# Another interleaving of two transformer units on each engine of an eight-core kernel

## The chip, the cores and the metric

The kernel runs on the eight cores of one Trainium2 chip. Every core runs the same program on its own two sequences of the batch of 16; the cores exchange nothing. The metric is the device time in microseconds (us) of the slowest core.

## The reference, cut to what matters

```python
# first part, "attn": gated delta-rule mixer of hidden_states (16, 256, 128), norm, @ Wo
# second part, "ffn": DEPTH = 6 layers on the same rows, two sub-layers each, with residuals
def attn_layer(x, Wqkv, qs, ksc, Wo):          # HEADS 16, DIM_HEAD 64, WINDOW 32
    q, k, v = split(x @ Wqkv)                   # 128 -> 3 * 1024
    q, k = l2norm(q) * qs, l2norm(k) * ksc
    q, k = rotate(q) , rotate(k)                # rotary, cos/sin tables with a scale
    sim = q_window @ k_window.T * 8             # 32 queries see 64 keys
    out = softmax(mask(sim)) @ v_window
    return out @ Wo
def ffn_layer(x, g, bln, W1, b1, W2, b2):
    xn = (x - mean) / sqrt(var + 1e-5) * g + bln
    a, gate = split(xn @ W1 + b1)               # 341 wide each
    return a * gelu(gate) @ W2 + b2
```

The change touches the second part alone (and the end of the mixer that the kernel has folded into its first unit).

## The kernel before, in words

`local_transformer` (from L884 on) has 12 **units**, unit u being layer u // 2 of the core's sequence u % 2. `pipeline(body)` (L957) writes out 13 **passes**: pass k calls `body(x, y)` with x = unit k and y = unit k - 1, and each engine has its own `body`, a plain list of steps. So the order of work on an engine is written out by hand: it takes the steps strictly in that order, each step waits for the semaphores that it needs (`need`), and a step that waits holds up all that stand behind it on its engine. A step whose unit is not `there` does nothing.

The steps of a unit, in the order of its data:

- ACT `high_half` (L1187) and DVE `low_half` (L1407) split the 256 columns of the state in two parts; PE `query_key` c = 0..7 and `value` n = 0..3 (both by L1703, three 128x512 matmuls each, into two banks in turn) project them.
- ACT `square` (L1195) and DVE `rotate` (L1421, L1427) read the bank, POOL `add` (L1074) joins the two products, DVE `sum_squares` (L1435), `floors` (L1444), ACT `roots` (L1286, L1288) and DVE `polish` (L1448 to L1452) make the norm in three groups (c = 0..3, 4..5, 6..7), POOL `scale` (L1084) applies it in one of four slots of `qk`.
- PE `turn_qk` (L1741) transposes, ACT (DVE for c = 4) `turned_out` (L1204, L1533) empties the one bank for that, ahead of the next `turn_qk`.
- ACT `mask_scores` (L1261) writes the mask in one of two score banks, PE `score` k = 0..3 (L1762, 64 small matmuls each) adds the scores, DVE `top` (L1474) and `shift` (L1483), ACT `exp` (L1223), DVE `total` (L1492, L1495) and POOL `norm` (L1093) make the softmax. `score(x, 2)` and `score(x, 3)` need all eight `turned_out`.
- PE `turn_probs` (L1776), ACT `probs_out` (L1231), PE `weigh` (L1792), ACT `heads_taken` (L1240), PE `turn_heads` (L1809), ACT `heads_out` (L1249), each on one bank, and PE `join_heads` (L1819), 16 matmuls.
- DVE `attended` (L1503), PE `mean` (L1827), DVE `centre` (L1510), ACT `square_centred` (L1270), PE `variance` (L1835), DVE `floor_variance` (L1517), ACT `norm_root` (L1295, L1298), DVE `polish_norm`, PE `spread` (L1844), DVE `deviate` (L1524), ACT `affine` (L1277), PE `ffn_in` (L1858), ACT `gelu` (L1307, with a table load at L1370 before and at L1379 after), DVE `hidden` (L1545), PE `ffn_out` (L1868), DVE `layer_out` (L1554).

In pass k the first steps of x (projection to the first two probabilities) run beside the last ones of y (from `exp(y, 2)` to `layer_out(y)`).

Once per layer the weights of the next one are made ready: SP loads them into `stage` (L1011), ACT `next_weights` n = 0..5 makes the high part (L141) and DVE `next_weights` the low part (L145) for `turns(x)`, x being a layer's second unit, and POOL `next_rotation` scales the tables (L136, two instructions). SP's own `body` (L1035) is not changed; it waits for the last low part (`conv_lo`) and for `rot_ready` before it loads the next `stage`, and puts the values of x through DRAM into `vw_first` or `vw_last` (`window`, L1031). In unit 0 POOL also does `mix` and `sum_mix`, ACT `exp_gate` and `square_mix`, DVE `gate_logits`, `gate_probs`, `norm_mix`, `turn_mix`, `add_mixer`, the end of the mixer; in unit 1 POOL clears `vw_last` (`zero_values`, L132).

## Time and profile before

| | us |
|---|---|
| median of 3 runs | 659.14 |
| lowest, highest | 658.03, 659.84 |
| span of the profiled execution, slowest core (2) | 657.8 |
| spans of the eight cores | 642.8 to 657.8 |
| PE, DVE, ACT, POOL busy on core 2 | 528.1, 505.1, 383.6, 329.1 |

The span runs from the first to the last instruction of a core. The profile gives the profiled execution's time as this span alone; it is 1.3 us below the median of the runs, which also count what lies around it, and within 0.3 us of the fastest. Its first 103 us are the mixer; the passes of the transformer follow, and the last unit drains from about 635 us on. Pass k is read here from its `join_heads` to that of pass k + 1: that of pass 7 starts at 422.3 us, of pass 8 at 466.1, of pass 9 at 508.4, of pass 10 at 551.4 and of pass 11 at 590.2.

### The profile page before, as it was taken

To read this page: it belongs to the slowest core of one execution; us is meant where nothing else is said; L and a number is where in the kernel's file an instruction comes from. 1 tells how busy PE (TensorE), PEld (TensorE's weight loads), DVE (VectorE), ACT (ScalarE), POOL (GpSimd) and SP (SyncE) were. 2 spreads that over 40 slices of the span, in tenths; PEclk is the share of its full clock that TensorE was granted. 3 is DMA by queue.
4 is the path that set the end of the run, shared out by engine and by line. 5 is a ranking of instruction groups with operands and counts; after the bars stand their busy time and mean duration, and the time that the engine had idled before them with its cause. 6 is when DMAs were issued, how large, how long until landed. Compare 5 with 4: busy or idle time off the path is not lost.

```text
span 657.8 us, 18768 instructions; the slowest of 8 cores (642.8 to 657.8 us)
## 1 busy us (share of the span) xinstructions
PE 528.1 (80%) x7564; PEld 415.8 (63%) x7564; DVE 505.1 (77%) x1036; ACT 383.6 (58%) x762; POOL 329.1 (50%) x300
## 2 busy tenths in 40 slices
PE   0982545599889889798798997969989889898775
PEld 0772522378677667677676776757768767677553
DVE  2499856878798888887779987898877898887412
ACT  2331333357756877566567766776676766866342
POOL 3070504756847556456356564573555647566110
PEclk9965556678779998698997999998998879998697
DMA  7740005330424713228424065240560321713200
GB/s 167 210 126 7 4 1 173 88 98 2 125 62 135 188 54 105 67 63 192 106 72 114 2 209 151 69 116 4 173 185 33 94 62 52 181 57 102 61 1 8
DMA packets 25382, 61.14 MB, mean 93 GB/s; under 512 B 3920, under 2 KB 7248, under 8 KB 24528
## 3 DMA queue, kind: packets, MB, share of 16 engines
q1 hardware_dynamic: 25296, 59.95, 33.5%
q8 instruction: 60, 0.98, 0.7%
q14 instruction: 26, 0.21, 0.1%
HBM read 47.09 MB, written 12.85 MB: 91 GB/s over the span
## 4 chain that ended last, share of the span: by engine, by line
PE 52%; DVE 16%; issue 8%; ACT 6%; POOL 3%; ACTq 0%; DVEq 0%; POOLq 0%
PE bank L1703 14%; PE bank L1792 7%; PE bank L1819 6%; PE bank L1762 5%; PE bank L1776 4%; PE bank L1741 4%; PE bank L1809 4%; PE bank L1868 3%; PE bank L1858 2%; DVE rot_a L1421 2%; ACT bank L1261 2%; DVE rot_b L1427 2%; DVE ss L1444 2%; POOL pr L1093 2%; DVE rstd_t L1450 1%
## 5 line engine op out<-in xcount | busy, mean ns | idle before, releaser
L1074 POOL TENSOR_TENSOR qk<-rot_a,rot_b 128x512 f32<-128x512 f32 x96 | 126.5, 1322 | 60.2 <-DVE rot_b L1427 37.5
L1084 POOL TENSOR_TENSOR qk<-qk,rn 128x512 f32<-128x512 f32 x96 | 103.8, 1091 | 61.8 <-DVE rn L1452 60.8
L1093 POOL TENSOR_TENSOR pr<-pr,prec 128x512 f32<-128x512 f32 x48 | 50.1, 1043 | 103.4 <-DVE prec L1495 103.4
L1195 ACT ACTIVATE sq<-bank 128x512 f32<-128x512 f32 x96 | 57.1, 594 | 48.1 <-DVE rot_b L1427 45.1
L1703 PE MATMUL bank<-w_hi,xs_hi 128*128 128x512 f32 x144 | 73.6, 511 | 12.8 <-ACT sq L1195 9.8
L1762 PE MATMUL bank<-kT,qT 64*32 64x64 f32 x3072 | 63.0, 239 | 26.0 <-ACT bank L1261 16.7
L1762 PEld LDWEIGHTS bank<-kT,qT 64*32 64x32 f32 x3072 | 54.1, 121 | 41.4 <-issue 39.9
L1421 DVE TENSOR_TENSOR rot_a<-bank,rot 128x512 f32<-128x512 f32 x96 | 65.5, 682 | 9.5 <-PE bank L1703 7.5
L1741 PE MATMUL bank<-ident,qk 128*128 128x128 f32 x384 | 67.0, 303 | 4.5 <-POOL qk L1084 3.4
L1427 DVE TENSOR_TENSOR rot_b<-bank,rot 128x512 f32<-128x512 f32 x96 | 65.2, 679 | 0.0
L1435 DVE TENSOR_REDUCE ss<-sq 128x8 f32<-128x512 f32 x96 | 62.7, 677 | 0.9
L1703 PE MATMUL bank<-w_lo,xs_hi 128*128 128x512 f32 x144 | 62.5, 434 | 0.0
L1703 PE MATMUL bank<-w_hi,xs_lo 128*128 128x512 f32 x144 | 62.3, 432 | 0.0
L1741 PEld LDWEIGHTS bank<-ident,qk 128*128 128x128 f32 x384 | 49.4, 154 | 20.1 <-issue 8.6
L1474 DVE TENSOR_REDUCE negmax<-bank 128x8 f32<-128x512 f32 x48 | 32.9, 686 | 16.9 <-PE bank L1762 16.7
L1703 PEld LDWEIGHTS bank<-w_hi,xs_hi 128*128 128x128 f32 x144 | 30.2, 210 | 24.7 <-ACT sq L1195 11.1
L1819 PE MATMUL bank<-oT,wb 128*128 128x256 f32 x192 | 44.3, 385 | 0.7 <-ACT oT L1249 0.7
L1858 PE MATMUL bank<-xn,wb 128*128 128x256 f32 x144 | 41.1, 415 | 1.1 <-ACT xn L1277 1.1
L1261 ACT ACTIVATE bank<-mask 128x512 f32<-128x512 bf16 x46 | 27.8, 604 | 24.0 <-DVE pr L1483 15.0
L1819 PEld LDWEIGHTS bank<-oT,wb 128*128 128x128 f32 x192 | 36.2, 192 | 7.4 <-ACT oT L1249 2.7
L1231 ACT ACTIVATE pT<-bank 128x512 f32<-128x512 f32 x48 | 28.7, 599 | 20.7 <-PE bank L1776 20.1
L1240 ACT ACTIVATE o_tok<-bank 128x512 f32<-128x512 f32 x48 | 28.5, 595 | 17.2 <-PE bank L1792 16.5
(216 smaller groups left out, 1136.9 us busy)
## 6 DMA issues: line engine op xcount, KB each, us to landing
value_scratch<-v SPq DMA_DIRECT2D x24, 512.0 KB, 3.2
stage<-in_wqkv SPq DMA_DIRECT2D x6, 1536.0 KB, 8.6
vw_first<-value_scratch SPq DMA_DIRECT2D x36, 256.0 KB, 5.0
vw_last<-value_scratch SPq DMA_DIRECT2D x36, 256.0 KB, 4.9
d_band<-in_band SPq DMA_DIRECT2D x8, 512.0 KB, 6.6
wb<-in_wb_all SPq DMA_DIRECT2D x6, 576.0 KB, 5.6
wb<-in_wb_all SPq DMA_DIRECT2D x6, 512.0 KB, 4.5
vw_first<-value_scratch SPq DMA_DIRECT2D x12, 192.0 KB, 3.8
```

Of the source, the lines that this page charges most:

```text
L1074: nc.gpsimd.tensor_tensor(qk[:, c % QK_SLOTS, :], rot_a[:, c % 2, :], rot_b[:, c % 2, :], ALU.add)\
L1084: nc.gpsimd.tensor_tensor(y, y, rn[:, x.q, 8 * c:8 * c + 8].unsqueeze(2).to_broadcast([P, 8, DH]), ALU.mult).then_inc(S["scaled"], 1)
L1093: nc.gpsimd.tensor_tensor(y, y, prec[:, k % 2, :].unsqueeze(2).to_broadcast([P, NPAIR, KEYS]), ALU.mult).then_inc(S["normed"], 1)
L1195: nc.scalar.activation(sq[:, c % 2, :], ps_proj[c % 2][:, :], ACT.Square).then_inc(S["squared"], 1)
L1421: nc.vector.tensor_tensor(rot_a[:, c % 2, :].rearrange("p (h d) -> p h d", h=8), ps_proj[c % 2][:, :].rearrange("p (h d) -> p h d", h=8), ...
L1427: nc.vector.tensor_tensor(rot_b[:, c % 2, :].rearrange("p (h a d) -> p h a d", h=8, a=2), swapped, sin, ALU.mult).then_inc(S["rotated"], 1)
L1435: nc.vector.tensor_reduce(ss[:, 8 * c:8 * c + 8], sq[:, c % 2, :].rearrange("p (h d) -> p h d", h=8), AX.X, ALU.add).then_inc(S["summed"], 1)
L1703: mm = nc.tensor.matmul(out[:, :], x[:, q, half * P:(half + 1) * P], w[:, cols:cols + CK], start=n == 0, stop=n == 2)
L1741: mm = nc.tensor.transpose(ps_turn[:, i * P:(i + 1) * P], qk[:, c % QK_SLOTS, i * P:(i + 1) * P], ident[:, :])
L1762: mm = nc.tensor.matmul(bank[w * WIN:(w + 1) * WIN, h * KEYS:(h + 1) * KEYS], qT[rows, x.q, h, q0:q0 + WIN], kT[rows, x.q, h, q0:q0 + KEYS ...
L1819: mm = nc.tensor.matmul(ps_c[:, 0:L], wo[:, c, :], oT[:, c, :], start=c == 0, stop=c == NPAIR - 1)
L1858: mm = nc.tensor.matmul(bank[:, i * L:(i + 1) * L], w1[:, g, c, :], xn[:, :], start=i == 0, stop=True, skip_group_check=True)
```

## The change

It moves steps within the four lists of POOL, ACT, DVE and PE. No step is added or taken away (the two table loads of ACT become functions of their own). Steps that stood at the end of `body` for x now stand at the head for y, or the reverse; as the passes are written out one after another, that alone changes nothing. On POOL `next_rotation` is called for x in place of y, that is one unit earlier.

```diff
--- before.py
+++ after.py
@@ -1124,40 +1124,40 @@
                     .then_inc(S["mixed"], 1)
 
             def body(x, y):
+                scale(y, 2)
+                add(y, 5)
+                zero_values(y, 5)
+                scale(y, 3)
                 scale(y, 4)
                 scale(y, 5)
                 add(y, 6)
+                zero_values(y, 6)
+                zero_values(y, 7)
                 scale(y, 6)
                 add(y, 7)
-                next_rotation(y)
+                mix(x, 0)
                 scale(y, 7)
+                next_rotation(x)
+                mix(x, 1)
                 norm(y, 0)
                 norm(y, 1)
+                mix(x, 2)
                 norm(y, 2)
+                mix(x, 3)
+                sum_mix(x)
+                zero_values(x, 0)
                 add(x, 0)
-                mix(x, 0)
-                mix(x, 1)
                 norm(y, 3)
                 add(x, 1)
-                mix(x, 2)
-                mix(x, 3)
                 add(x, 2)
-                sum_mix(x)
                 add(x, 3)
-                zero_values(x, 0)
+                zero_values(x, 1)
+                zero_values(x, 2)
+                zero_values(x, 3)
                 scale(x, 0)
-                zero_values(x, 1)
                 scale(x, 1)
-                zero_values(x, 2)
+                zero_values(x, 4)
                 add(x, 4)
-                zero_values(x, 3)
-                scale(x, 2)
-                zero_values(x, 4)
-                add(x, 5)
-                zero_values(x, 5)
-                scale(x, 3)
-                zero_values(x, 6)
-                zero_values(x, 7)
 
             pipeline(body)
 
@@ -1297,6 +1297,16 @@
                 need(act, S["rstd_spread"], x.u)
                 nc.scalar.activation(rstd[:, :], var_log[:, :], ACT.Exp, scale=-0.5).then_inc(S["var_rooted"], 1)
 
+            def gelu_table(x):
+
+                if x.there:
+                    nc.scalar.preload_act_table_set(GELU_TABLE)
+
+            def exp_table(x):
+
+                if x.there:
+                    nc.scalar.preload_act_table_set(EXP_LN_TABLE)
+
             def gelu(x, c):
 
                 if not x.there:
@@ -1322,67 +1332,65 @@
                 nc.scalar.activation(tail.squares, tail.mixed, ACT.Square).then_inc(S["mixed_sq"], 1)
 
             def body(x, y):
+                mask_scores(y, 3)
+                exp(y, 1)
+                high_half(x)
                 probs_out(y, 0)
-                high_half(x)
-                exp_gate(x)
-                next_weights(y, 5)
                 exp(y, 2)
                 heads_taken(y, 0)
                 probs_out(y, 1)
+                next_weights(y, 5)
                 heads_out(y, 0)
+                exp_gate(x)
                 exp(y, 3)
+                heads_taken(y, 1)
                 square(x, 0)
-                heads_taken(y, 1)
                 probs_out(y, 2)
+                heads_out(y, 1)
                 square(x, 1)
-                heads_out(y, 1)
                 heads_taken(y, 2)
                 probs_out(y, 3)
                 square(x, 2)
+                square_mix(x)
                 heads_out(y, 2)
+                heads_taken(y, 3)
                 square(x, 3)
-                heads_taken(y, 3)
                 value_out(x, 0)
                 value_out(x, 1)
+                heads_out(y, 3)
                 roots(x, 0)
-                heads_out(y, 3)
-                next_weights(x, 0)
                 square(x, 4)
                 square(x, 5)
-                square_mix(x)
+                next_weights(x, 0)
+                turned_out(x, 0)
                 next_weights(x, 1)
-                turned_out(x, 0)
+                square_centred(y)
+                roots(x, 1)
                 next_weights(x, 2)
-                square_centred(y)
                 turned_out(x, 1)
+                square(x, 6)
                 norm_root(y)
-                roots(x, 1)
-                square(x, 6)
-                next_weights(x, 3)
                 turned_out(x, 2)
                 square(x, 7)
+                turned_out(x, 3)
+                next_weights(x, 3)
                 affine(y)
-                turned_out(x, 3)
                 value_out(x, 2)
                 value_out(x, 3)
                 roots(x, 2)
-                if y.there:
-                    nc.scalar.preload_act_table_set(GELU_TABLE)
+                gelu_table(y)
                 gelu(y, 0)
                 gelu(y, 1)
                 gelu(y, 2)
                 mask_scores(x, 0)
                 turned_out(x, 5)
+                mask_scores(x, 1)
+                exp_table(y)
+                turned_out(x, 6)
+                exp(x, 0)
+                mask_scores(x, 2)
+                turned_out(x, 7)
                 next_weights(x, 4)
-                mask_scores(x, 1)
-                if y.there:
-                    nc.scalar.preload_act_table_set(EXP_LN_TABLE)
-                turned_out(x, 6)
-                mask_scores(x, 2)
-                exp(x, 0)
-                turned_out(x, 7)
-                mask_scores(x, 3)
-                exp(x, 1)
 
             act.wait_ge(S["prepared"], f.PREPARED + 1)
             pipeline(body)
@@ -1634,63 +1642,63 @@
                     .then_inc(S["mixer_done"], 1)
 
             def body(x, y):
+                gate_logits(x)
+                total(y, 1)
+                gate_probs(x)
                 shift(y, 2)
+                top(y, 3)
                 low_half(x)
-                gate_logits(x)
-                top(y, 3)
                 total(y, 2)
                 shift(y, 3)
                 rotate(x, 0)
+                next_weights(y, 5)
                 total(y, 3)
                 rotate(x, 1)
-                gate_probs(x)
+                sum_squares(x, 0)
                 rotate(x, 2)
-                sum_squares(x, 0)
                 sum_squares(x, 1)
                 rotate(x, 3)
-                next_weights(y, 5)
                 sum_squares(x, 2)
                 sum_squares(x, 3)
+                norm_mix(x)
                 floors(x, 0)
+                rotate(x, 4)
                 polish(x, 0)
-                rotate(x, 4)
                 rotate(x, 5)
                 sum_squares(x, 4)
+                sum_squares(x, 5)
+                floors(x, 1)
+                turn_mix(x)
                 attended(y)
-                sum_squares(x, 5)
-                norm_mix(x)
                 centre(y)
                 rotate(x, 6)
                 floor_variance(y)
-                floors(x, 1)
+                rotate(x, 7)
                 polish_norm(y)
-                rotate(x, 7)
+                polish(x, 1)
                 deviate(y)
-                polish(x, 1)
                 sum_squares(x, 6)
-                turn_mix(x)
                 sum_squares(x, 7)
                 floors(x, 2)
+                next_weights(x, 0)
                 turned_out(x, 4)
-                polish(x, 2)
-                next_weights(x, 0)
                 next_weights(x, 1)
                 next_weights(x, 2)
+                polish(x, 2)
+                next_weights(x, 3)
                 hidden(y, 0)
                 hidden(y, 1)
-                next_weights(x, 3)
+                add_mixer(x)
                 hidden(y, 2)
                 top(x, 0)
                 shift(x, 0)
-                next_weights(x, 4)
                 top(x, 1)
                 total(x, 0)
-                add_mixer(x)
                 shift(x, 1)
                 layer_out(y)
+                next_weights(x, 4)
+                top(x, 2)
                 out_add(y)
-                top(x, 2)
-                total(x, 1)
 
             dve.wait_ge(S["loaded_const"], 48)
             pipeline(body)
@@ -1896,47 +1904,47 @@
                 query_key(x, 0)
                 turn_heads(y, 0)
                 weigh(y, 1)
+                turn_probs(y, 2)
                 query_key(x, 1)
-                turn_probs(y, 2)
+                turn_heads(y, 1)
                 query_key(x, 2)
-                turn_heads(y, 1)
                 weigh(y, 2)
                 turn_probs(y, 3)
                 query_key(x, 3)
                 turn_heads(y, 2)
                 weigh(y, 3)
                 value(x, 0)
+                turn_heads(y, 3)
                 value(x, 1)
-                turn_heads(y, 3)
                 query_key(x, 4)
                 query_key(x, 5)
                 join_heads(y)
                 turn_qk(x, 0)
-                query_key(x, 6)
                 mean(y)
                 turn_qk(x, 1)
+                query_key(x, 6)
+                variance(y)
                 query_key(x, 7)
-                variance(y)
                 turn_qk(x, 2)
-                spread(y)
                 value(x, 2)
                 turn_qk(x, 3)
+                spread(y)
                 value(x, 3)
                 ffn_in(y, 0)
+                project_mix(x)
                 turn_qk(x, 4)
-                project_mix(x)
                 ffn_in(y, 1)
                 turn_qk(x, 5)
                 ffn_in(y, 2)
                 score(x, 0)
                 turn_qk(x, 6)
                 score(x, 1)
+                ffn_out(y)
                 turn_qk(x, 7)
-                ffn_out(y)
+                score(x, 2)
                 turn_output(y)
-                score(x, 2)
+                score(x, 3)
                 turn_probs(x, 0)
-                score(x, 3)
                 weigh(x, 0)
                 turn_probs(x, 1)
 
```

## Rows read from the trace of the kernel before

**Rows 1.** Page, part 4: shares of the chain that ended last, by engine.

```profile
PE 52%; DVE 16%; issue 8%; ACT 6%; POOL 3%; ACTq 0%; DVEq 0%; POOLq 0%
```

**Rows 2.** Busy by stretch: us; PE, PEld, DVE, ACT, POOL busy; clock; DMA share; GB/s.

```profile
508.40:551.40 43.00, 38.98 (x530) 31.03 (x529) 38.49 (x74) 30.95 (x61) 25.83 (x23) 0.88 0.26 70
551.40:590.20 38.80, 34.71 (x529) 27.64 (x529) 33.23 (x68) 27.78 (x55) 22.33 (x21) 1.00 0.43 112
```

**Rows 3.** The same columns for parts of passes 10, 7 and 9.

```profile
570.70:578.20 7.50, 6.25 (x177) 5.07 (x178) 6.91 (x13) 4.51 (x10) 2.08 (x2) 1.00 0.77 182
578.20:590.20 12.00, 12.00 (x148) 9.54 (x147) 10.12 (x22) 9.98 (x20) 7.19 (x7) 1.00 0.04 13
...
445.90:453.90 8.00, 7.73 (x177) 6.08 (x178) 6.16 (x12) 4.12 (x8) 2.08 (x2) 0.76 0.01 4
453.90:466.10 12.20, 12.13 (x148) 9.45 (x147) 11.18 (x24) 9.85 (x20) 7.50 (x6) 1.00 0.16 46
...
530.80:542.80 12.00, 11.72 (x227) 9.12 (x224) 10.84 (x21) 7.72 (x15) 3.77 (x4) 0.82 0.02 3
```

**Rows 4.** Waits of PE, 161 to 635 us: us in total, times, longest.

```profile
PE bank L1844 <- DVE rstd L1452: 16.8, 11, 1.6
PE bank L1762 <- ACT bank L1261: 16.7, 15, 1.9
PE bank L1792 <- issue: 8.8, 4, 3.0
PE bank L1762 <- issue: 8.6, 5, 3.0
```

**Rows 5.** Timeline of PE in pass 10: start, duration, idle time before and releaser.

```profile
567.98 1.10 PE L1762 MATMUL bank<-kT,qT 64*32 64x64 f32 x64 [1.30 <-ACT bank L1261]
...
570.89 0.63 PE L1741 MATMUL bank<-ident,qk 128*128 128x128 f32 x4 [0.20 <-ACT qT L1204]
571.35 1.46 PE L1868 MATMUL bank<-gate,wb 128*128 128x256 f32 x6
...
576.81 1.08 PE L1792 MATMUL bank<-vw_first,pT 128*32 128x128 f32 x31 [0.99 <-issue]
```

**Rows 6.** Timeline of PE in passes 7 and 9, the second scores.

```profile
442.05 0.94 PE L1762 MATMUL bank<-kT,qT 64*32 64x64 f32 x50 [1.29 <-ACT bank L1261]
445.23 0.65 PE L1762 MATMUL bank<-kT,qT 64*32 64x64 f32 x14 [2.25 <-issue]
...
528.89 1.93 PE L1762 MATMUL bank<-kT,qT 64*32 64x64 f32 x64 [1.79 <-ACT bank L1261]
```

**Rows 7.** Timeline of DVE and POOL in pass 7, conversions and rotation.

```profile
436.99 3.83 DVE L145 TENSOR_TENSOR w_lo<-stage,w_hi 128x512 fp32r<-128x512 f32 x3
...
444.26 0.68 DVE L145 TENSOR_TENSOR w_lo<-stage,w_hi 128x512 fp32r<-128x512 f32 x1
...
440.23 1.85 POOL L136 TENSOR_TENSOR rot<-rot_base,stage 128x256 f32<-128x256 f32 x2
442.04 1.49 POOL L1084 TENSOR_TENSOR qk<-qk,rn 128x512 f32<-128x512 f32 x1
```

**Rows 8.** Timeline of PE and ACT in the drain, a turn and its answer.

```profile
624.84 1.12 PE L1776 MATMUL bank<-ident,pr 128*128 128x128 f32 x4
...
626.00 0.60 ACT L1231 ACTIVATE pT<-bank 128x512 f32<-128x512 f32 x1 [0.42 <-PE bank L1776]
...
626.74 1.27 PE L1792 MATMUL bank<-vw_last,pT 128*32 128x128 f32 x32
```

**Rows 9.** Timeline in pass 0 and pass 11: mixing, a late projection, the output turned.

```profile
108.69 2.10 POOL L1112 TENSOR_TENSOR vw_last<-vw_last,g_probs 128x512 f32<-128x512 f32 x2 [1.65 <-DVE g_probs L1606]
...
130.97 0.79 PE L1703 MATMUL bank<-w_hi,xs_hi 128*128 128x512 f32 x1 [4.73 <-ACT sq L1195]
...
617.28 1.01 PE L1881 MATMUL bank<-ident,state 64*128 64x64 f32 x4 [1.10 <-DVE state L1554]
```

**Rows 10.** Page, part 3: the queue that brings instructions to PE.

```profile
q8 instruction: 60, 0.98, 0.7%
```

## Prediction, made before the result was known

> **What bounds the kernel now.** I read the views from coarse to fine. First the shares of the chain that ended last [rows 1]: PE holds 52% of it, DVE 16%, and 8% is "issue", time in which PE waited for nothing that the profile shows. So PE is the first suspect, but not alone. Next the busy time by stretch, pass by pass [rows 2]. The quickest pass, 10, takes 38.8 us with PE busy 34.71; pass 9 takes 43.0 with DVE busy 38.49, as it converts the next layer's weights. The clock column says more: 1.00 in pass 10, 0.88 in pass 9.
>
> Then I cut passes in three. The front reaches from `join_heads` to the end of `score(x, 1)`, the turn from there to the next `query_key(x, 0)`, the back from there to the next join. In the back PE is busy 12.00 of 12.00 us [rows 3]: there only PE counts, and PE's work is unchanged. In the turn it is busy 6.25 of 7.5. The waits of PE [rows 4] name what is left: 16.8 us ahead of `spread` (11 times), 16.7 ahead of scores for their mask (15 times), and 8.8 + 8.6 us of "issue" inside the small matmuls of `weigh` and `score`. All of that lies in front and turn. The first two are waits on the order of ACT and DVE, which this change can move.
>
> **Front, odd passes.** In pass 7 `score(x, 1)` waits 1.29 us for its mask, in pass 9 1.79 [rows 6]. The mask waits for `hidden(y, 1)`, and that stands behind three weight conversions on DVE, 3.83 us beside busy POOL, where one alone takes 0.68 [rows 7]. After the change two of them stand ahead of `polish(x, 2)`, for which POOL must wait, so that POOL is quiet beside them: I count 2 x (3.83 / 3 - 0.68) = 1.2 us saved. The fourth conversion moves ahead of `hidden(y, 0)`, +0.7. POOL's rotation (1.85 us, ahead of the last `scale` [rows 7]) goes one unit earlier, ahead of `norm(y, 0)`, where POOL waits anyway; as the last `turn_qk` stood just behind `score(x, 1)`, that frees 0.5 at most, and I take 0.2. `floors(x, 2)` has fewer steps before it, so the table load and the first mask come some 0.3 earlier. Sum 1.2 - 0.7 + 0.2 + 0.3 = 1.0 us gained. Bounds: a gain of 1.79, the longest such wait, or a loss of 0.7, if the conversions are no quicker. Five passes (1, 3, 5, 7, 9): **-5.0**.
>
> **Front, the six other passes.** `mean(y)` loses its cover, `query_key(x, 6)`: it now waits for DVE's `attended` behind one `turn_qk`. On the other side the wait ahead of `spread` shrinks, as `value(x, 2)` and a `turn_qk` now stand before it. `norm_root(y)` moves back behind `roots(x, 1)` and `square(x, 6)` on ACT, which eats that gain again. What is left is that the first score comes a little earlier; it waits 1.30 us in pass 10 [rows 5]. I take 0.2 of it. Bounds: the whole 1.30 gained, or 0.8 lost, the answer priced next, if nothing covers it ahead of `mean`. **-1.2** for six.
>
> **The turn.** Here the new order is worse. Before, `ffn_out` (1.46 us [rows 5]) lay between `turn_qk(x, 7)` and `score(x, 2)`, which needs what ACT takes out of that turn; now the two follow each other. And `score(x, 3)` lay between `turn_probs(x, 0)` and `weigh(x, 0)`; now nothing does. The drain shows such an answer uncovered [rows 8]: the turn ends at 624.84 + 1.12 = 625.96, ACT copies from 626.00 to 626.60, `weigh` starts at 626.74: 0.78 us. Twice that is 1.56. Against it, the short waits for the last `turn_qk` (0.20 [rows 5]) and before `turn_probs(x, 1)` go. DVE gates the next projection too, through `low_half`, now behind `top(y, 3)`; it comes about as late as PE's new order. I take +0.85 a pass; bounds 0 and 1.56.
>
> Some of this falls into a hole that is there. Passes 2, 4, 6 and 10 stop for "issue" at `weigh(x, 0)`, 0.99 us in pass 10 [rows 5], 8.8 in all [rows 4]. If that stop ends when PE's next block of instructions is in, it ends at the same moment though PE arrives later. So I charge seven passes of eleven: 7 x 0.85 = **+6.0**. The trace's instruction queue brings 0.98 MB in 60 packets [rows 10], 16.3 KB each, and the stops end at no engine's work, which fits.
>
> The Trainium skill, "Runtime: NRT & Kernel Launch", section "Instruction fetch mechanics", agrees with that size (blocks of 16 KiB) but calls the cost of crossing a block "mostly hidden". By that rule the new waits would fall into no hole; the rows of stops speak against it here.
>
> **The back.** `turn_heads(y, 3)` and `value(x, 1)` change places, `turn_probs(y, 2)` and `query_key(x, 1)` too; DVE's conversion n = 5 comes some steps earlier, and SP's load of `stage`, which waits for it, with it. PE is the bound there and its work is the same: 0. Cover: DVE is busy 10.12 of 12.0 us there in pass 10 and 11.18 of 12.2 in pass 7 [rows 3], which has the conversion, and if a conversion makes a `rotate` late it costs up to its own 0.68, in five passes. `window` and both other loads of SP stand where they stood.
>
> **The clock.** Score matmuls take 1.10 us at the higher level (2.4 GHz) and 1.93 at the lower (1.2 GHz) [rows 5, 6]. The turn of pass 9 took 12.0 us at clock 0.82 where that of pass 7 took 8.0 [rows 3]. Three turns of the trace are like that, of passes 3, 5 and 9, all odd, all after PE had stood idle ahead of `score(x, 1)` (1.79 us in pass 9). With that idle time halved I count one fewer: **-4.0**. Bounds: all three gone, -12; or two more, +8, since the two new waits fall in just this stretch.
>
> **Once each.** In pass 0 `low_half` and `query_key` wait for `gate_probs`, and POOL does all four `mix` (2.10 us for two [rows 9]) and `sum_mix` before `add(x, 0)`, which holds up `rotate(x, 2)`; but `norm_mix` no longer stands before `rotate(x, 6)`, for which PE waited 4.73 us [rows 9]. I take +0.7, bounds -4 and +4. In pass 11 `turn_output` moves behind `score(x, 2)`, which hides its wait of 1.10 [rows 9]: **-1.0**. `zero_values` goes into POOL's idle time: 0; uncovered it is some microseconds of POOL, of which PE saw little.
>
> **Sum.** -5.0 - 1.2 + 6.0 + 0 - 4.0 + 0.7 - 1.0 = -4.5 us, on a profiled span of 657.8: 653.3. The median of the runs stands 1.3 above that span, so the forecast is 659.14 - 4.5 = **654.6 us**. The mechanism in one line: less waiting in the front, more in the turn, and the clock decides by how much they differ.
>
> **Rivals.**
>
> *The turn decides (slower).* The two uncovered answers, at `score(x, 2)` and `weigh(x, 0)`, thin out PE's work just where it is thinnest, and turns that ran at the higher clock fall to the lower one. Without the clock term the sum is -0.5. With two more low turns it is -0.5 + 8.0 = +7.5: 666.6 us. It decides as soon as one more turn is low than before. For it: PE is only 6.25 busy of 7.5 us there already. Against it: the two waits are short beside the 1.3 to 1.8 us that go.
>
> *No hole for the new waits (same).* The stops of "issue" are not shortened, by whatever they are made: all eleven passes pay, 11 x 0.85 = 9.4 in place of 6.0. The sum becomes -1.1: 658.0 us. This is also what the skill's rule, above, would give. The same number stands for a change that mostly reorders steps which nobody waits for.
>
> *The clock stays up (much faster).* If the front's idle time made all three low turns, all three go: -0.5 - 12.0 = -12.5, 646.6 us. For it: all three are odd passes. Against it: pass 7 had 1.29 and 2.25 us idle there [rows 6] and its turn still took 8.0.
>
> **How the numbers follow.** Chances: forecast 0.38, much faster 0.12, same 0.18, slower 0.32. A measurement of this kernel tells about 0.3%, 2 us, from no change; so faster 0.50, same 0.18, slower 0.32. The likeliest case's own range is 648 to 657, from its front term (-8.9 to +3.5 in five passes) and its turn. The range for all reaches to the faster rival and some 3.5 below, for a back and a start that gain, and to the slower rival and 1.5 above it: 643 to 668.
>
> **What the new profile would show.** Right: the wait ahead of `score(x, 1)` in odd passes under 1 us and odd fronts about 1 us shorter; a new idle time of PE of 0.7 to 0.8 us ahead of `score(x, 2)` and of `weigh(x, 0)`, released by ACT, in at least six passes, and turns of 8.3 us or more where the clock is 1.00 and no stop falls; a shorter stop of "issue" where there is one; backs of 12.0; a wait of PE ahead of `mean`, a shorter one ahead of `spread`. Wrong: the turns as quick as before, or odd fronts no shorter, or backs longer than 12.5 us because DVE's conversion makes a `rotate` late. If low-clock turns number four or more, the slower rival holds; if none, the faster.

## The result, and the profile after

The kernel after the change takes 666.0 us (median of 6 runs), against 658.74 for the kernel before beside it: a ratio of 1.009, interval 1.005 to 1.013. It is slower by 0.9%, where 654.6 us and "faster" were forecast. The time lies inside the range and on the figure of the rival "The turn decides" (666.6). Medians here are of all executions of a kernel, while ratios leave out the slow ones (one half of the chip behind the other at a lower clock, or over 1.5% above the quickest), so the two can differ by 1 or 2 us, and the profiled executions of experiments 6, 7 and 8 are such slow ones.

The profiled execution took 666.11 us; its slowest core, core 2, has a span of 664.3. The shares of the chain that ended last:

```profile
PE 49%; DVE 13%; issue 8%; ACT 7%; POOL 6%; ACTq 0%; POOLq 0%; DVEq 0%
```

and the spans of its quickest and slowest core:

```profile
core 1: 644.3 us, clock 0.896
core 2: 664.3 us, clock 0.864
```

Against [rows 1], PE and DVE have less of the chain, ACT and POOL more. The cores are 20.0 us apart, and the metric takes the slowest.

The waits of PE, from 161 to 641 us of core 2 (total us, times, longest), to be held against [rows 4]:

```profile
PE bank L1770 <- ACT bank L1261: 11.9, 11, 1.4
PE bank L1770 <- issue: 10.5, 5, 3.1
PE bank L1800 <- ACT pT L1231: 7.6, 11, 0.7
PE bank L1770 <- ACT kT L1204: 7.6, 11, 0.7
PE bank L1835 <- DVE state L1511: 7.4, 11, 1.2
PE bank L1866 <- ACT xn L1277: 5.4, 11, 0.6
```

The numbers of PE's lines have grown by 8. The mask wait (16.7 before) is 11.9, and the wait ahead of `spread` (16.8) is gone. In their place are four that before did not have: ahead of `mean` (7.4), ahead of `ffn_in` (5.4), and, in all eleven passes, ahead of `score(x, 2)` and `weigh(x, 0)` (7.6 each, 0.69 us a time). The two big waits of before made 33.5 us, the five on engines here make 39.9: idle time has moved more than it has changed, and 15.2 of it now lie in the turn. Counted whole, over passes 1 to 10 and all cores, PE is idle for 4.9 us a pass before and 4.8 after.

Stretches of core 2, with the columns of [rows 2]: turn and back of pass 8, the front of pass 9, and the turn of pass 4.

```profile
493.90:501.20 7.30, 5.93 (x178) 4.94 (x178) 6.38 (x13) 4.46 (x10) 2.09 (x2) 1.00 0.74 181
501.20:513.40 12.20, 12.20 (x147) 9.28 (x146) 10.20 (x20) 9.94 (x20) 7.19 (x6) 1.00 0.01 1
513.40:533.20 19.80, 17.05 (x208) 13.00 (x206) 17.13 (x40) 15.34 (x32) 13.03 (x12) 1.00 0.50 140
318.20:330.20 12.00, 10.63 (x179) 8.53 (x179) 7.02 (x14) 3.96 (x8) 2.79 (x3) 0.50 0.28 74
```

And two turns of the kernel before, of passes 9 and 4, on the same core, cut where the first projection starts:

```profile
530.80:539.10 8.30, 8.03 (x182) 6.40 (x179) 7.21 (x14) 5.22 (x10) 2.08 (x2) 0.74 0.01 3
314.20:320.60 6.40, 5.98 (x179) 4.93 (x179) 6.18 (x12) 4.30 (x9) 2.08 (x2) 1.00 0.60 131
```

The back is still PE's alone. A turn at clock 1.00 and without a stop takes 7.3 us; at 0.50, the lower level of 1.2 GHz, it takes 12.0. Pass 4, an even one, had the full clock before.

PE in the turns of passes 4 and 8, each after `ffn_out` or from it on:

```profile
322.56 3.25 PE L1770 MATMUL bank<-kT,qT 64*32 64x64 f32 x128 [0.69 <-ACT kT L1204]
325.74 1.11 PE L1784 MATMUL bank<-ident,pr 128*128 128x128 f32 x4
327.54 1.93 PE L1800 MATMUL bank<-vw_first,pT 128*32 128x128 f32 x32 [0.69 <-ACT pT L1231]
...
493.83 1.56 PE L1876 MATMUL bank<-gate,wb 128*128 128x256 f32 x6
495.23 0.60 PE L1749 MATMUL bank<-ident,qk 128*128 128x128 f32 x4
495.87 0.60 ACT L1204 ACTIVATE kT<-bank 128x512 f32<-128x512 f32 x1 [0.90 <-PE bank L1749]
496.52 2.03 PE L1770 MATMUL bank<-kT,qT 64*32 64x64 f32 x128 [0.69 <-ACT kT L1204]
498.48 0.66 PE L1784 MATMUL bank<-ident,pr 128*128 128x128 f32 x4
499.18 0.60 ACT L1231 ACTIVATE pT<-bank 128x512 f32<-128x512 f32 x1 [1.37 <-PE bank L1784]
499.83 1.08 PE L1800 MATMUL bank<-vw_first,pT 128*32 128x128 f32 x32 [0.69 <-ACT pT L1231]
```

PE turns, ACT copies for 0.60 us, PE goes on: the answer is uncovered twice, and costs 0.69 us each time at either clock. In [rows 5] `ffn_out` and `score(x, 3)` lay over both.

DVE's first three conversions in pass 9 (start, duration, number of instructions at the end):

```profile
526.80 0.68 DVE L145 TENSOR_TENSOR w_lo<-stage,w_hi 128x512 fp32r<-128x512 f32 x1
527.41 0.68 DVE L1541 COPY qT<-bank 128x512 f32<-128x512 f32 x1
528.01 1.27 DVE L145 TENSOR_TENSOR w_lo<-stage,w_hi 128x512 fp32r<-128x512 f32 x2
```

POOL stands idle from 526.86 to 529.87 us, waiting for `polish(x, 2)`, and the last two take 1.27 us together, where three beside a busy POOL took 3.83 [rows 7]. PE after them, at `score(x, 0)` and `score(x, 1)`:

```profile
530.54 1.10 PE L1770 MATMUL bank<-kT,qT 64*32 64x64 f32 x64 [0.81 <-ACT bank L1261]
531.57 0.66 PE L1749 MATMUL bank<-ident,qk 128*128 128x128 f32 x4
532.15 1.10 PE L1770 MATMUL bank<-kT,qT 64*32 64x64 f32 x64
```

The second scores (532.15) wait for nothing, where they waited 1.79 us for their mask before [rows 6]; the first ones wait 0.81.

Over the eight cores of both profiled executions, the mean of each part, worked out from each core's timeline (joins, ends of `score(x, 1)`, first projections; passes 1 to 10, that is ten turns on each of eight cores, 40 odd and 40 even):

| us | before | after |
|---|---|---|
| first `join_heads` at | 161.9 | 163.8 |
| front, odd passes | 22.70 | 19.98 |
| front, even passes | 19.58 | 20.08 |
| turn, odd / even | 8.43 / 8.29 | 8.99 / 9.57 |
| back, odd / even | 12.19 / 12.72 | 12.52 / 12.74 |
| pass 11 | 45.2 | 44.3 |
| turns at clock 0.97 or more, of 80: number, mean | 29, 7.52 | 35, 8.05 |
| other turns: number, mean | 51, 8.83 | 45, 10.23 |
| of these odd / even | 40 / 11 | 16 / 29 |
| their mean, odd / even | 8.43 / 10.31 | 10.09 / 10.32 |
| PE idle in the turn, odd / even | 0.53 / 1.83 | 2.04 / 2.15 |
| the rest of the turn, odd / even | 7.89 / 6.46 | 6.95 / 7.43 |

Odd fronts give 13.6 us; the turns take 9.2, even fronts 2.5, backs 1.7, the start 1.9; pass 11 gives 0.9. That is about +1 us in these two executions. The last rows say what the pooled ones hide: turns below the full clock moved from odd to even passes. Before, every odd turn of every core was one of them; after, 16 of 40 are, but 29 even ones in place of 11. An even turn of that kind takes the same 10.3 us before and after. Over the timed runs the mean of the cores rose from some 649.8 to 653.5 us, by 4, and the slowest core by 7: the standard deviation over the cores of a run rose from 4.4 to 6.4 us. Turns of the changed kernel lie between 7.2 and 12.6 us, and which cores have the long ones differs.

### The profile page after: what moved, and what is told of

It is laid out like the page before. It is cut to its first block, busy times and chain, and to the rows that moved or that the text cites. A ratio compares the mean times of both kernels' runs of the same rounds, so it can differ in the third digit from the quotient of the medians.

```text
span 664.3 us, 18767 instructions; the slowest of 8 cores (644.3 to 664.3 us)
## 1 busy us (share of the span) xinstructions
PE 528.0 (79%) x7564; PEld 405.1 (61%) x7564; DVE 472.6 (71%) x1036; ACT 381.5 (57%) x762; POOL 324.7 (49%) x300
## 4 chain that ended last, share of the span: by engine, by line
PE 49%; DVE 13%; issue 8%; ACT 7%; POOL 6%; ACTq 0%; POOLq 0%; DVEq 0%
PE bank L1711 12%; PE bank L1770 9%; PE bank L1800 8%; PE bank L1784 5%; PE bank L1749 4%; PE bank L1876 4%; PE bank L1817 3%; DVE rot_a L1429 3%; POOL qk L1074 3%; DVE ss L1443 3%; DVE rot_b L1435 2%; DVE ss L1452 2%; POOL qk L1084 2%; ACT sq L1195 1%; ACT gate L1317 1%
## 5 line engine op out<-in xcount | busy, mean ns | idle before, releaser
L1084 POOL TENSOR_TENSOR qk<-qk,rn 128x512 f32<-128x512 f32 x96 | 101.7, 1070 | 77.6 <-DVE rn L1460 75.9
L1770 PE MATMUL bank<-kT,qT 64*32 64x64 f32 x3072 | 60.7, 240 | 30.9 <-ACT bank L1261 12.2
L1711 PE MATMUL bank<-w_hi,xs_hi 128*128 128x512 f32 x144 | 72.7, 505 | 13.7 <-ACT sq L1195 8.3
L1770 PEld LDWEIGHTS bank<-kT,qT 64*32 64x32 f32 x3072 | 52.7, 120 | 42.1 <-issue 30.2
L1443 DVE TENSOR_REDUCE ss<-sq 128x8 f32<-128x512 f32 x96 | 64.1, 679 | 7.1 <-ACT sq L1195 6.2
L1749 PE MATMUL bank<-ident,qk 128*128 128x128 f32 x384 | 61.8, 285 | 8.1 <-POOL qk L1084 3.2
L1749 PEld LDWEIGHTS bank<-ident,qk 128*128 128x128 f32 x384 | 46.8, 146 | 27.4 <-issue 14.8
L1711 PE MATMUL bank<-w_hi,xs_lo 128*128 128x512 f32 x144 | 59.8, 415 | 0.0
L1711 PE MATMUL bank<-w_lo,xs_hi 128*128 128x512 f32 x144 | 59.6, 414 | 0.0
L1491 DVE TENSOR_TENSOR pr<-bank,negmax 128x512 f32<-128x512 f32 x48 | 32.5, 678 | 21.2 <-PE bank L1784 20.6
L1204 ACT ACTIVATE kT<-bank 128x512 f32<-128x512 f32 x48 | 28.6, 596 | 32.5 <-PE bank L1749 32.3
L1240 ACT ACTIVATE o_tok<-bank 128x512 f32<-128x512 f32 x48 | 28.7, 598 | 20.0 <-PE bank L1800 19.9
```

The costliest lines, as they stand in the source:

```text
L1084: nc.gpsimd.tensor_tensor(y, y, rn[:, x.q, 8 * c:8 * c + 8].unsqueeze(2).to_broadcast([P, 8, DH]), ALU.mult).then_inc(S["scaled"], 1)
L1443: nc.vector.tensor_reduce(ss[:, 8 * c:8 * c + 8], sq[:, c % 2, :].rearrange("p (h d) -> p h d", h=8), AX.X, ALU.add).then_inc(S["summed"], 1)
L1711: mm = nc.tensor.matmul(out[:, :], x[:, q, half * P:(half + 1) * P], w[:, cols:cols + CK], start=n == 0, stop=n == 2)
L1749: mm = nc.tensor.transpose(ps_turn[:, i * P:(i + 1) * P], qk[:, c % QK_SLOTS, i * P:(i + 1) * P], ident[:, :])
L1770: mm = nc.tensor.matmul(bank[w * WIN:(w + 1) * WIN, h * KEYS:(h + 1) * KEYS], qT[rows, x.q, h, q0:q0 + WIN], kT[rows, x.q, h, q0:q0 + KEYS ...
```

## The experiments

All ratios are to the kernel before, timed on the same chip beside each (659.47 us for experiments 1, 4, 7 and 8, 657.74 for 2, 3 and 9, 660.23 for 5, 6 and 10). A step back from "after" is read against after's 1.009.

**1. The turn as before.** The change, with PE's turn in the order of before:

```diff
                 score(x, 1)
-                ffn_out(y)
                 turn_qk(x, 7)
-                score(x, 2)
+                ffn_out(y)
                 turn_output(y)
-                score(x, 3)
+                score(x, 2)
                 turn_probs(x, 0)
+                score(x, 3)
                 weigh(x, 0)
```

> The changed order, but PE takes the steps from turn_qk(x, 7) to turn_probs(x, 1) in the order of before: ffn_out lies again between turn_qk(x, 7) and score(x, 2), and score(x, 3) between turn_probs(x, 0) and weigh(x, 0). Theory 'the two uncovered answers': both waits of PE for ACT, 0.69 us each in every pass of the changed kernel, vanish, the turn at full clock falls from 7.2 us to 6.6 or less, fewer turns run at the lower clock, and as the odd fronts keep their gain (22.7 us before, 20.0 after, mean of the cores) the slowest core comes to 648 to 657 us. Rival 'the turn is held by DVE' (low_half behind top(y, 3), the waits only stand where PE would wait for the projection's input instead): a new wait of 0.6 us or more ahead of query_key(x, 0) and no more than 3 us gained, 662 to 666. Rival 'the start': unchanged at 664 to 668, with the first join still some 2 us later than before.

Measured: 652.3 us, ratio 0.986 (0.981 to 0.991). That is 2.3% less than after: 13.7 us from one median to the other, about 15 by the two ratios, of which this one rests on three executions. So the rest of the change is a gain of 1.4%, and the two exchanges of PE turn it into a loss. Pass 7 of its core 1, with both answers covered again:

```profile
433.89 0.66 PE L1749 MATMUL bank<-ident,qk 128*128 128x128 f32 x4 [0.51 <-POOL qk L1084]
434.38 1.46 PE L1876 MATMUL bank<-gate,wb 128*128 128x256 f32 x6
435.77 1.10 PE L1770 MATMUL bank<-kT,qT 64*32 64x64 f32 x64
436.80 0.66 PE L1784 MATMUL bank<-ident,pr 128*128 128x128 f32 x4
437.39 1.10 PE L1770 MATMUL bank<-kT,qT 64*32 64x64 f32 x64
438.42 1.08 PE L1800 MATMUL bank<-vw_last,pT 128*32 128x128 f32 x32
```

Neither score nor `weigh` waits; `turn_qk(x, 7)`, in its old place just behind `score(x, 1)`, waits 0.51 us for POOL. Of 80 turns 37 have the full clock, at 7.45 us (after: 35 at 8.05), and 43 not, at 9.17 (after: 45 at 10.23). Their number is the same; each kind is shorter. PE's idle time in the turn falls from 2.04 to 1.48 us in odd passes and from 2.15 to 1.28 in even ones, so part of the 1.38 us given back returns as other waits. Of the 43 low turns 26 are even, so with the exchanges undone most of the low turns of even passes stay.

**2. The two exchanges alone,** on the kernel before:

```diff
                 score(x, 1)
-                turn_qk(x, 7)
                 ffn_out(y)
-                turn_output(y)
+                turn_qk(x, 7)
                 score(x, 2)
-                turn_probs(x, 0)
+                turn_output(y)
                 score(x, 3)
+                turn_probs(x, 0)
                 weigh(x, 0)
```

> The kernel before, with the two swaps of PE alone (ffn_out(y) ahead of turn_qk(x, 7); score(x, 3) ahead of turn_probs(x, 0)). Theory 'the two uncovered answers': turns grow by 0.8 us at full clock and by more at the lower clock, 9 to 14 us in all, 668 to 673. Rival 'they hurt only with the new orders of ACT and DVE' (mask and exponential of the second scores behind turned_out(x, 7), low_half behind top(y, 3)): 4 us or less, 659 to 663.

Measured: 670.44 us, 1.020 (1.015 to 1.025): 12.7 us, from the other side the same price. Its waits of PE, core 0:

```profile
PE bank L1770 <- ACT bank L1261: 17.5, 17, 2.1
PE bank L1852 <- DVE rstd L1460: 16.9, 11, 1.7
PE bank L1770 <- ACT kT L1204: 7.9, 11, 1.0
PE bank L1800 <- ACT pT L1231: 6.2, 9, 0.7
```

The old waits for the mask and ahead of `spread` stand as in [rows 4], and both answers come on top. The mean turn grows by 1.2 us in odd passes and 0.9 in even ones; 63 of 80 turns are below the full clock (before: 51), 38 odd ones and 25 even ones (before: 40 and 11).

**3. Each exchange by itself.** After, with only `turn_qk(x, 7)` ahead of `ffn_out` again:

```diff
                 score(x, 1)
-                ffn_out(y)
                 turn_qk(x, 7)
+                ffn_out(y)
                 score(x, 2)
```

> The changed order with one swap undone on PE: turn_qk(x, 7) again ahead of ffn_out(y), score(x, 3) still ahead of turn_probs(x, 0). The wait ahead of score(x, 2) goes (0.69 us a pass), the one ahead of weigh(x, 0) stays. If both waits cost alike, about half of what both swaps together gave back (13.7 us from the changed kernel's 666.0): 658 to 661. If the wait ahead of weigh(x, 0) is the one that costs, because what stands behind it also carries the next pass: 662 to 666.

Measured: 652.87 us, 0.990 (0.985 to 0.995), 1.9% below after. And after, with only `turn_probs(x, 0)` ahead of `score(x, 3)` again:

```diff
                 turn_output(y)
-                score(x, 3)
                 turn_probs(x, 0)
+                score(x, 3)
                 weigh(x, 0)
```

> The changed order with the other swap undone on PE: score(x, 3) again between turn_probs(x, 0) and weigh(x, 0), ffn_out(y) still ahead of turn_qk(x, 7). The wait ahead of weigh(x, 0) goes, the one ahead of score(x, 2) stays. If both cost alike: 658 to 661. If this is the one that costs: 652 to 656.

Measured: 658.6 us, 1.000 (0.996 to 1.005), 0.9% below after. Two waits of the same 0.69 us are worth 1.9% and 0.9%; the intervals of these two runs do not meet, so the first is the dearer one. Both together gave 2.3%, which the intervals do not tell from the sum of 2.8. Why the one ahead of `score(x, 2)` costs more no run tells.

**4. The once-only steps as before** (`gate_logits`, `gate_probs`, `norm_mix`, `turn_mix`, `add_mixer`, `mix`, `sum_mix`, `zero_values`, `exp_gate`, `square_mix`, `project_mix`). The core of the edit, on POOL:

```diff
                 norm(y, 2)
-                mix(x, 3)
-                sum_mix(x)
-                zero_values(x, 0)
                 add(x, 0)
+                mix(x, 0)
+                mix(x, 1)
```

> The changed order, but the steps that exist once (gate_logits, gate_probs, norm_mix, turn_mix, add_mixer on DVE, mix, sum_mix, zero_values on POOL, exp_gate, square_mix on ACT) stand where they stood before. Theory 'the start': mixing ahead of add(x, 0) costs PE two waits of 5.1 us each ahead of the first projections; with it undone the first join comes 2 us earlier in the mean of the cores (163.8 to 162 us) and the slowest core is 2 to 4 us quicker, 662 to 664. Rival 'the start is a wash' (the waits of 5.1 us replace one of 4.7 and three of 1.3 to 2.3): within 1 us of the changed kernel, 665 to 667.

Measured: 669.74 us, 1.017 (1.013 to 1.020): not faster than after (1.005 to 1.013), rather slower. In its profile the start until the first join takes 2.4 us more than in after, and the front of pass 1 has 23.3 us where after has 19.7. The theory that the start had lost the time falls. The longer front of pass 1 comes from the fills, as the next experiment shows.

**5. `zero_values` as before,** in a single execution. After, with the eight fills of POOL where before had them:

```diff
                 scale(y, 2)
+                zero_values(y, 4)
                 add(y, 5)
...
                 scale(y, 3)
+                zero_values(y, 6)
+                zero_values(y, 7)
                 scale(y, 4)
```

> The changed order with POOL's eight zero_values where they stood before (behind add(x, 3), scale(x, 0), scale(x, 1), add(x, 4) and so on). Looked at is the front of pass 1 alone, which took 23.8 us before and 19.7 after in the mean of the cores. If the clearing of vw_last held up the scales: 22.5 to 23.8 us again. If the front of pass 1 gained by the weights, as the other odd ones: 19.5 to 20.5. The forecast counted nothing for these steps.

Measured: a single run of 665.86 us, which alone tells nothing at this size. But the front of pass 1 takes 23.2 to 23.3 us on every core, against 19.7 in after. PE there, on its core 1, with the two waits that after has not:

```profile
176.60 0.66 PE L1749 MATMUL bank<-ident,qk 128*128 128x128 f32 x4 [1.82 <-POOL qk L1084]
...
182.85 0.63 PE L1749 MATMUL bank<-ident,qk 128*128 128x128 f32 x4 [1.47 <-DVE qT L1541]
```

In after, on the same core, neither turn waits (172.96 and 177.75 us). Fills of 0.95 us ahead of a `scale` put that off, and PE's turn waits for it: a fill of POOL starts at 174.60, the `scale` behind it at 175.51, PE's turn at 176.60. So in the changed order the place of `zero_values` is worth 3.5 us, once. In the kernel before, with the fills in the old place, PE waited only 0.46 us for POOL in that front and mostly for its masks, so not all of the 3.5 can be booked as a gain against before.

**6. `next_weights` as before** on ACT and DVE, all else of the change kept. On DVE:

```diff
                 floors(x, 2)
-                next_weights(x, 0)
                 turned_out(x, 4)
+                polish(x, 2)
+                next_weights(x, 0)
                 next_weights(x, 1)
                 next_weights(x, 2)
-                polish(x, 2)
-                next_weights(x, 3)
                 hidden(y, 0)
                 hidden(y, 1)
+                next_weights(x, 3)
```

> The changed order with next_weights on ACT and DVE where they stood before; everything else as changed, the rotation too. Theory 'the weights hold the odd fronts': odd fronts rise from 20.0 us to 21.8 or more, with a wait ahead of score(x, 1) of 1.3 to 1.9 us again; slowest core 670 to 676 us. Rival 'the other steps of the front did it': odd fronts at 20 to 20.8, 664 to 668.

Measured: 678.14 us, 1.036 (1.027 to 1.045), 2.6% above after. Odd fronts take 23.41 us on the mean of the cores (after: 19.98), with a mask wait of 2.21 (both scores) and a new one of 1.09 ahead of `variance`, which waits for ACT's `square_centred`, now behind three conversions. Two conversions of DVE in its pass 5, and POOL beside them:

```profile
356.36 1.75 DVE L145 TENSOR_TENSOR w_lo<-stage,w_hi 128x512 fp32r<-128x512 f32 x1
...
361.20 0.68 DVE L145 TENSOR_TENSOR w_lo<-stage,w_hi 128x512 fp32r<-128x512 f32 x1
```

```profile
355.85 1.71 POOL L1074 TENSOR_TENSOR qk<-rot_a,rot_b 128x512 f32<-128x512 f32 x1
...
363.39 1.04 POOL L1093 TENSOR_TENSOR pr<-pr,prec 128x512 f32<-128x512 f32 x1 [4.37 <-DVE prec L1503]
```

The same operation takes 1.75 us while POOL works and 0.68 while it is idle (359.0 to 363.4), and POOL's own instruction beside the slow one took 1.71 where the mean of its 96 is 1.31 in after. This is the price on which the front term was built, and it is real: in all 40 odd fronts of before the second to fourth conversions took 1.53, 1.76 and 1.10 us, in after 0.71, 0.68 and 0.68. The experiment moves ACT's conversions too, and the new wait ahead of `variance` is theirs, so its 3.4 us a front are not the price of DVE's alone.

**7. Weights and rotation alone,** on the kernel before. The edit on DVE, beside the like on ACT and that of experiment 8 on POOL:

```diff
                 floors(x, 2)
-                turned_out(x, 4)
-                polish(x, 2)
                 next_weights(x, 0)
+                turned_out(x, 4)
                 next_weights(x, 1)
                 next_weights(x, 2)
+                polish(x, 2)
+                next_weights(x, 3)
                 hidden(y, 0)
                 hidden(y, 1)
-                next_weights(x, 3)
```

> The kernel before, with three things of the change alone: POOL's next_rotation one unit earlier, and the next_weights of ACT and of DVE where the change has them. Theory 'the weights hold the odd fronts': odd fronts fall from 22.7 us to 20 to 21 in the mean of the cores, even ones stay at 19.5, turns as before, so 5 x 2 = 10 us, 647 to 651 us for the slowest core. Rival 'the gain of the odd fronts comes from the other steps of ACT and DVE' (turned_out(x, 5) and the masks, hidden): odd fronts above 22 us and 656 to 660.

Measured: 658.22 us, 0.997 (0.993 to 1.001): not told from no change. Odd fronts fell only to 21.85 us on the mean: to 19.9 and 20.2 in passes 5 and 9, but in passes 3 and 7 they took 23.3 and 23.1, with 2.5 and 2.8 us of "issue". Waits of PE on its core 7:

```profile
PE bank L1770 <- issue: 17.8, 8, 4.1
PE bank L1770 <- ACT bank L1261: 9.1, 11, 1.3
```

The mask wait went from 16.7 to 9.1, and the stops inside `score` from 8.6 [rows 4] to 17.8. The time is the rival's, but the fronts lie between the two theories, and the rival's cause is not shown either: what one wait gave back, a stop that ends at no engine's work took. Though DVE's conversions ran nearly as quick as in after (0.98, 0.68 and 0.68 us), they gave 0.85 of the 2.72 us that odd fronts lost under the whole change.

**8. The rotation alone,** on the kernel before:

```diff
                 add(y, 7)
-                next_rotation(y)
                 scale(y, 7)
+                next_rotation(x)
                 norm(y, 0)
```

> The kernel before, with POOL's next_rotation one unit earlier and nothing else. If the rotation (1.85 us ahead of the last scale) holds up the last turn_qk of odd passes: up to 0.5 us in each of five, 656 to 658 us. If that wait is covered: 658 to 660, no difference that can be told.

Measured: 662.14 us, 1.004 (1.000 to 1.008), odd fronts 22.82: no gain from it.

**9. `mean` covered, the turn as before.** Experiment 1, and in PE's front two projections again ahead of `mean` and of `variance`:

```diff
                 join_heads(y)
                 turn_qk(x, 0)
+                query_key(x, 6)
                 mean(y)
                 turn_qk(x, 1)
-                query_key(x, 6)
+                query_key(x, 7)
                 variance(y)
-                query_key(x, 7)
                 turn_qk(x, 2)
```

> As e1_turn_back, and on PE query_key(x, 6) stands again ahead of mean(y), and query_key(x, 7) ahead of variance(y), while value(x, 2) and a turn_qk stay ahead of spread(y). If the 0.6 to 0.7 us that PE waits ahead of mean(y) in each pass lies on the path, it goes and the fronts fall from 20.0 to 19.4 us: 6 to 7 us in eleven passes, 645 to 648 us. If the time only comes back ahead of ffn_in (which waits 0.5 us for ACT's affine) or of query_key, since DVE and ACT set that chain: 651 to 654, as e1_turn_back.

Measured: 641.32 us, 0.975 (0.969 to 0.981). It is the quickest of all, 2.5% under before and 3.3% under after. Front and turn of pass 4 on its core 0:

```profile
290.80:309.40 18.60, 17.04 (x207) 13.05 (x205) 13.88 (x36) 13.17 (x28) 13.91 (x14) 1.00 0.50 137
309.40:315.90 6.50, 6.03 (x182) 4.96 (x179) 6.19 (x13) 4.66 (x10) 2.72 (x3) 1.00 1.01 244
```

and the start of that front on PE:

```profile
294.64 0.48 PE L1711 MATMUL bank<-w_hi,xs_hi 128*128 128x512 f32 x1
...
295.50 0.70 PE L1835 MATMUL bank<-state,mean_w 128*128 128x256 f32 x2
```

The projection lies where PE had waited, and `mean` starts at once. Every even front is 18.6 us on all eight cores (before 19.58, after 20.08 on the mean), and 46 of 80 turns have the full clock; of the others only 14 are even. Against experiment 1 the kernel is quicker by 11 us by the medians and 7 by the ratios, where 6 to 7 were expected. But even fronts fell by 1.5 us instead of 0.6 (from 20.09), while of the odd ones those of passes 5 and 9 fell by 1.0 and those of passes 3 and 7 grew. How much each of the two projections gives was not separated. Stops of "issue" have become its largest idle time (12.5 + 10.0 us on core 0, inside `score` and `weigh`).

**10. One step further:** on experiment 9, ACT's `turned_out(x, 1)` ahead of `roots(x, 1)`, since there a turn of PE waits for it, 0.55 us or so a pass:

```diff
                 square_centred(y)
-                roots(x, 1)
-                next_weights(x, 2)
                 turned_out(x, 1)
                 square(x, 6)
                 norm_root(y)
+                roots(x, 1)
                 turned_out(x, 2)
+                next_weights(x, 2)
```

> As e7_mean_covered, and on ACT turned_out(x, 1) stands ahead of roots(x, 1) and next_weights(x, 2), which go behind norm_root(y) and turned_out(x, 2). In e7_mean_covered turn_qk waits 0.8 us for that copy in odd passes and 0.3 in even ones, and ffn_in 0.5 for affine. If these lie on the path: fronts 0.5 us shorter, 634 to 639 us. If DVE's rotate and polish set the pace there (POOL's scale then comes late): 640 to 643, as e7_mean_covered.

Measured: 646.82 us, 0.981 (0.975 to 0.987): not better than experiment 9. On the mean of the cores `turn_qk` waits 0.32 us a pass for ACT in place of 0.68, but with `turn_probs` 0.77 for POOL in place of 0.62, and "issue" is 1.65 in place of 1.44; all its idle time is 3.95 us a pass where experiment 9 has 3.85. It only moved.

## Why the prediction was wrong

**The turn: right mechanism, a term too small by half. This is the first step that failed.** Both waits came where and as they were forecast, released by ACT, 0.69 us against the 0.78 read in the drain [rows 8]. The sum took +0.85 in seven passes, +6.0 in all; undone, they give 13.7 us (experiment 1), added alone they cost 12.7 (experiment 2). On the mean of the cores it is 11.4 (653.5 to 642.1) and 11.6 (648.4 to 660.0); the metric is the slowest core, and that moved more. The size was wrong in odd passes. There PE's idle time in the turn rose by 1.51 us, close to the bound of 1.56: two waits make 1.38, the short waits that go gave back 0.44, and 0.57 of "issue" stand where none stood. In even turns idle time rose by 0.32. Over ten passes that is 9.2 us of idle time where the sum had charged 5.1 for the same ten.

**The hole** was there: "issue" ahead of `weigh` in even passes fell from 1.68 to 0.83 us on the mean of the cores, so it took in most of the second wait. One of the four stops was misread: that of pass 4 on core 2 lies at 325.75 us, 5 us behind the first projection, in the back. By the Trainium skill, "Runtime: NRT & Kernel Launch", "Instruction fetch mechanics", the crossing of a block of instructions is mostly hidden; stops of up to 4.1 us were measured here (experiment 7), but whether they are such crossings no run tells.

**The clock: the term of -4.0 failed too, and it stood on a misread row.** The stretch that was read as the turn of pass 9, 12.0 us at 0.82 [rows 3], has 227 matmuls where a turn has some 180. The first projection starts earlier:

```profile
539.07 0.47 PE L1703 MATMUL bank<-w_hi,xs_hi 128*128 128x512 f32 x1
```

So that turn took 8.3 us at 0.74, like those of passes 1, 5 and 7 (8.1 to 8.4); only that of pass 3 was long (10.9 at 0.50), and pass 8, an even one, had 9.9 at 0.76. Not three odd turns were below the full clock but all five, on every core, and the 4.0 us for one of them was read off that too long stretch. Without the term the sum is -0.5.

What the clock did is more than either side said. With the wait ahead of `score(x, 1)` gone in odd passes (1.58 us on the mean of the cores before, none after), 24 of the 40 odd turns rose to the full clock, the way the forecast had it. But that wait alone does not decide: in experiment 7 it is gone too, and 35 of the 40 stay low. The number goes with all of PE's idle time in the odd front: 4.35 us before (40 low), 3.88 in experiment 7 (35), 2.62 in after (16), and 5.82 in experiment 6 (37). And 18 more of the 40 even turns fell from the full clock, two per core and more: the mechanism and the count of the rival "The turn decides". The turn apart from PE's waits became 0.94 us shorter in odd passes and 0.97 longer in even ones, together nothing. So the rival's figure of 666.6 is met by luck: its +8.0 for two more low turns was paid back in odd passes, and the loss came from the waits. What lowers the clock in even passes is not isolated; their fronts have 2.8 us of idle time before and after, and the exchanges alone do it (11 to 25 of 40, experiment 2), and so does the rest of the change without them (26, experiment 1). The pooled means, 8.83 to 10.23 us for turns below the full clock, are mostly this change of mix.

**Odd fronts: right, and too small.** -1.0 each was forecast and -2.7 measured (-2.4 without pass 1, where the fills moved too), with the bound of the gain at -1.79. The wait ahead of `score(x, 1)` went from 1.58 to none, under the 1 us that was named; both mask waits together fell from 2.29 to 0.68. The cause was named in part: the conversions are needed, for with them back the front is 23.4 (experiment 6), but alone, with the rotation, they gave 0.85 (experiment 7). Which other moves gave the rest was not isolated. The rotation alone gives nothing (experiment 8), where 0.2 a pass was taken.

**`zero_values`: 0 forecast, 3.5 us measured in the changed order,** all in the front of pass 1 (experiment 5). POOL's idle time was looked at over stretches; but a fill ahead of a `scale` delays just that, and PE stood behind it.

**Even fronts: -0.2 forecast, +0.5 measured,** the bound of a loss having been 0.8. `mean` waits 0.62 us uncovered, and the mask wait became 1.42, not shorter. Experiment 9 shows what covering `mean` and `variance` was worth: 1.5 us in every even front.

**The back** was forecast at 0; it grew by 0.3 in odd passes, and PE is still busy for all of it. **The start** was +0.7; it is +1.9 in the profiles, but in experiment 4 the old order had a start 2.4 us longer still. **Pass 11** was -1.0, measured -0.9.

In sum: the gains forecast ahead of the turn were 6.2 us and came to some 11 in the profiles (odd fronts 13.6, even ones -2.5), the loss forecast was 6.0 and is 11 to 15, and the 4.0 of the clock did not come. The direction hung on the last two.

## What to carry to other kernels

An answer between two engines that loses its cover costs about its own length in every pass, here twice 0.69 us in eleven passes, 15.2 us, of which 11 to 15 came back when they were covered again; credit little for the waits that go and for holes that may take it in, and price it by putting the one step back. Before a stretch is called slow, check that it holds the same work as the one beside it: its count of matmuls would have told here. And do not pool stretches of two kinds: 51 low turns became 45, but odd and even passes had changed places. A bundle of reorderings is best taken apart: here one part was worth +2.3%, the rest -1.4%, and the best version is the change without that part and with one more cover.

## What was not expected of the hardware

- The cores of one program differ by 20.0 us in one execution (644.3 to 664.3), though all do the same work, and each has its own pattern of low-clock turns. In the kernel before, all eight had every odd turn below the full clock.
- Stops of "issue" among the small matmuls reach 4.1 us, and in two kernels with fewer other waits they were longer: 1.13 us a pass on the mean of the cores before, 1.56 in experiment 7, 1.44 in experiment 9. In after they were shorter, 0.89. What ends them no run here tells; this stays open.
- The same conversion on DVE took 0.68 us beside an idle POOL and up to 1.75 us beside a busy one, and POOL's instruction beside it was longer too (1.71 against 1.31).
